# A two-layer graph network on one core: index lists held in SBUF and copied to their slots by ScalarE, edge data and keys loaded two chunks at a time

**Profile.** The page is one execution under the profiler, slowest core; times in us unless marked ns, Lnnn a source line. Parts: engine busy times, 40 slices in busy tenths (PEclk is TensorE's granted clock), DMA queues, the critical chain, the costliest instruction groups (busy, mean ns, idle before and its releaser), DMA issues.

```text
span 6173.5 us, 74403 instructions
## 1 busy us (share of the span) xinstructions
PE 3796.8 (62%) x19469; PEld 2515.1 (41%) x19563; DVE 2894.9 (47%) x6134; ACT 737.3 (12%) x2424; POOL 3085.7 (50%) x3210
## 2 busy tenths in 40 slices
PE   0064333335555556566577777787777778777778
PEld 0053223322222233222245455555555555555556
DVE  2098223234343343333355555555555555554555
ACT  0000000000000000000121222222222222222222
POOL 7602555554444545555454545555545545554553
PEclk9999555557777777777787878777877877877787
DMA  1001111110000000010010111111101101111110
GB/s 41 16 0 30 27 27 29 27 26 15 15 14 14 16 14 15 15 16 15 16 20 18 21 19 20 20 20 19 21 19 20 20 19 19 19 20 19 19 20 13
DMA packets 238296, 119.48 MB, mean 19 GB/s; under 512 B 148880, under 2 KB 226065, under 8 KB 238161
## 3 DMA queue, kind: packets, MB, share of 16 engines
q0 software_dynamic: 102528, 52.70, 5.9%
q1 hardware_dynamic: 124969, 48.99, 3.5%
q10 hardware_dynamic: 10768, 17.44, 0.8%
HBM read 113.94 MB, written 4.92 MB: 19 GB/s over the span
## 4 chain that ended last, share of the span: by engine, by line
PE 33%; another core or an unknown queue 33%; issue 15%; DVE 13%; DVEq 5%; ACT 2%; ACTq 0%
PE ps L729 12%; PE ps L610 9%; PE ps L717 6%; DVE acc_b L858 3%; PE ps L644 2%; DVE prod_a L962 2%; DVE prod_a L971 2%; DVEq L926 1%; PE ps L632 1%; DVEq L925 1%; ACT hid L546 1%; ACT q L558 1%; PE ps L676 1%; PE ps L763 1%
## 5 line engine op out<-in xcount | busy, mean ns | idle before, releaser
L431 POOL DMA_INDIRECT g<-table,idx x2980 | 2861.5, 960 | 2960.2 <-issue 906.5
L729 PE MATMUL ps<-w_s,hid 128*128 128x256 f32 x3328 | 1100.1, 481 | 423.1 <-ACT hid L546 319.2
L729 PEld LDWEIGHTS ps<-w_s,hid 128*128 128x128 f32 x3328 | 753.9, 238 | 986.9 <-issue 463.7
L921 DVE TENSOR_TENSOR acc_a<-acc_a,ps 33x68 f32 (+1 forms) x416 | 91.7, 220 | 1838.2 <-remote 1626.5
L644 PE MATMUL ps<-split_s,prod_a 128*128 128x512 bf16 x1674 | 625.3, 453 | 220.8 <-DVE prod_a L962 110.6
L546 ACT ACTIVATE hid<-ps,b_s 64x512 f32<-64x512 f32 x416 | 283.0, 680 | 2391.4 <-remote 1487.7
L717 PE MATMUL ps<-ef,w_s 32*64 32x512 f32 x832 | 537.9, 726 | 41.1 <-issue 39.4
L1152 DVE TENSOR_TENSOR prod_b<-ps,q 128x768 f32<-128x768 f32 x416 | 395.9, 952 | 344.4 <-remote 254.8
L1167 DVE TENSOR_REDUCE msg_b<-prod_b 128x128 f32<-128x1024 f32 x416 | 502.8, 1209 | 0.0
L610 PE MATMUL ps<-onehot,g 128*33 128x68 f32 x2880 | 280.3, 270 | 305.3 <-issue 201.7
L610 PEld LDWEIGHTS ps<-onehot,prod_a 128*128 128x128 f32 x3328 | 453.8, 211 | 34.4 <-issue 16.6
(11 more groups left out here) (127 smaller groups left out, 2755.2 us busy)
## 6 DMA issues: line engine op xcount, KB each, us to landing
g<-table,idx POOLq DMA_INDIRECT x2980
ef<-edge_t SPq DMA_DIRECT2D x208, 128.0 KB
ef<-src_rows ACTq DMA_DIRECT2D x27, 512.0 KB
prod_b<-src_rows SPq DMA_DIRECT2D x124, 64.0 KB
idx<-src_chunks SPq DMA_DIRECT2D x416, 4.0 KB
g<-x_rows,idx POOLq DMA_INDIRECT x224
sh<-sh_chunks SPq DMA_DIRECT2D x208, 16.0 KB
table<-hn ACTq DMA_DIRECT2D x5, 320.0 KB, 3.5
```

Of the source, the lines that this page charges most:

```text
L431: pool.indirect_dma_start(out=g[:, j, t, 0:FEAT], out_offset=None, in_=table, in_offset=bass.IndirectOffsetOnAxis(ap=idx[:, j, t:t + 1], a ...
L729: mm = pe.matmul(w_ps[h][:, t, :], hid[:, h, P * t:P * t + P], w2_s[:, :], start=True, stop=True)
```

**Starting point.**

| | before |
|---|---|
| time, median of 3 | 6167.56 us (6155.94 to 6192.51) |
| profiled execution | 6175.36 us, span 6173.5 us |
| TensorE (PE) busy | 3796.8 us, 62% |
| GpSimd (POOL) busy | 3085.7 us, 50% |
| VectorE (DVE) busy | 2894.9 us, 47% |
| ScalarE (ACT) busy | 737.3 us, 12% |
| granted TensorE clock, mean | 0.757 |
| DMA packets | 238296, of them 148880 under 512 B |

**Computes.**

```
h = relu(layernorm(x))
# layer 1
agg = segment_sum((h * rsqrt(deg_out))[src], dst) * rsqrt(deg_in)
x = x + relu(agg @ W + b)
h = relu(layernorm(x)); s, v = h[:, :8], h[:, 8:].reshape(n, 8, 3)
# layer 2, for every edge
w = (relu(edge_attr_32 @ W1 + b1) @ W2 + b2).reshape(e, 4, 8, 8)
m0 = 0.25 * ((s[src] * sh0) . w_000 + C110 * (v[src] . sh1) . w_110)
m1 = 0.25 * (s[src] * sh1) . w_011 + 0.25 * (v[src] * sh0) . w_101
out = segment_sum(concat(m0, m1), dst) + skip(s, v)
x = x + out
```

**Modification.** The whole list of sources (`src_all`) is held in SBUF, in space that is free at the time: `src_i` in the buffer that later holds the split table, `alone_i` at the end of `acc_b`, and `src_i` again in layer 2. ScalarE copies 8 columns of it to the slot `idx[:, j, :]` where SyncE loaded them from DRAM before; the copies stand at fixed places in ScalarE's program. Only the first four lists of layer 1 and the first four of layer 2 are still loaded from DRAM. Edge features, edge coefficients and keys are loaded for two chunks in one transfer. The host arrays are laid out for that.

```diff
+PAIRS = RING // 2
+ALONE = EARLY + RING * A_ITERS
...
-        dst_i, src_i, src_p, src_b, src_r = (acc_a[:, k * T_ALL:(k + 1) * T_ALL].bitcast(I32) for k in range(5))
+        dst_i, src_p, src_b, src_r = (acc_a[:, k * T_ALL:(k + 1) * T_ALL].bitcast(I32) for k in range(4))
+        src_i = split_s[:, :, :, :].rearrange("p a k w -> p (a k w)")[:, 0:2 * T_ALL].bitcast(I32)
+        alone_at = early_at + EARLY * TILES * FEAT
+        alone_i = acc_b[:, alone_at:alone_at + T_ALL - ALONE * TILES].bitcast(I32)
+        assert alone_at + T_ALL - ALONE * TILES <= ACC_W
...
+            sp.dma_start(alone_i, src_all[:, ALONE * TILES:]).then_inc(alone_in, 16)
...
-            def load0(i):
-                for j in range(RING):
-                    sp.wait_ge(gathered[j], GATH * (i + 1))
-                    sp.dma_start(idx[:, j, :], load_from(src_chunks, RING * i + RING + j)).then_inc(idx_in[j], 16)
-            def load_key(c, j):
-                row = src_rows[c:c + 1, MADE * P:] if isinstance(c, int) else src_rows[bass.ds(c, 1), MADE * P:]
-                sp.dma_start(keys[:, j, :], row.to_broadcast([P, P])).then_inc(keys_in[j], 16)
-            def load1(i, alone):
-                for j in range(RING):
-                    sp.wait_ge(gathered[j], landed1(i, alone))
-                    sp.dma_start(idx[:, j, :], load_from(src_chunks, RING * i + (EARLY + RING + j))).then_inc(idx_in[j], 16)
-                    if alone:
-                        sp.wait_ge(key_ready, number(i, j) + 1)
-                        load_key(RING * i + (EARLY + RING + j), j)
+            def load_keys(pair, p):
+                row = src_made[pair:pair + 1, :] if isinstance(pair, int) else src_made[bass.ds(pair, 1), :]
+                sp.dma_start(keys[:, 2 * p:2 * p + 2, :].rearrange("p j e -> p (j e)"),
+                             row.to_broadcast([P, 2 * P])).then_inc(keys_in[p], 16)
+            def next_keys(i):
+                for p in range(PAIRS):
+                    sp.wait_ge(key_ready, number(i, 2 * p + 1) + 1)
+                    load_keys(PAIRS * i + ((EARLY + RING) // 2 + p), p)
             def load_from(dram, c):
                 return dram[c] if isinstance(c, int) else dram[bass.ds(c, 1)].rearrange("a p k -> (a p) k")
-            with sp.Fori(0, EARLY_ITERS - 1) as i:
-                load0(i)
             sp.dma_start(early_src, src_rows[0:1, :].to_broadcast([P, CHUNK])).then_inc(early_src_in, 16)
-            load0(EARLY_ITERS - 1)
...
-            with sp.Fori(0, A_ITERS) as i:
-                load1(i, False)
             sp.wait_ge(added1, A_UNITS)
-            for j in range(RING):
-                load_key(EARLY + RING * A_ITERS + j, j)
+            for p in range(PAIRS):
+                load_keys(ALONE // 2 + p, p)
             with sp.Fori(A_ITERS, REG_ITERS - 1) as i:
-                load1(i, True)
+                next_keys(i)
             for j in range(RING):
                 sp.wait_ge(gathered[j], landed1(REG_ITERS - 1, True))
                 sp.dma_start(idx[:, j, :], src_chunks[j]).then_inc(idx_in[j], 16)
-                sp.dma_start(sh[:, j, :, :], sh_chunks[j].rearrange("p (t d) -> p t d", d=4)).then_inc(sh_in[j], 16)
+            def load_sh(pair, p):
+                sp.dma_start(sh[:, 2 * p:2 * p + 2, :, :].rearrange("p j t d -> p (j t d)"),
+                             load_from(sh_pairs, pair)).then_inc(sh_in[p], 16)
+            def load_ef(pair, p):
+                sp.dma_start(ef[64 * p:64 * p + 64, :], load_from(edge_pairs, pair)).then_inc(ef_in[p], 16)
+            for p in range(PAIRS):
+                load_sh(p, p)
+            sp.wait_ge(row_made, M_ALL)
+            sp.dma_start(src_i, src_all).then_inc(src_loaded, 16)
             sp.wait_ge(mid_ready, BLOCKS)
-            for j in range(RING):
-                sp.dma_start(ef[32 * j:32 * j + 32, :], edge_t[j]).then_inc(ef_in[j], 16)
+            for p in range(PAIRS):
+                load_ef(p, p)
             sp.wait_ge(rows_ready, 1)
             blocks2 = counter(sp, "sp_blocks2")
             with sp.Fori(0, ITERS - 1) as i:
                 final = final_blocks(sp, RING * i + (LOOK - 1))
-                for j in range(RING):
-                    c = RING * i + j
+                for p in range(PAIRS):
+                    c = RING * i + (2 * p + 1)
+                    pair = PAIRS * i + (PAIRS + p)
                     sp.wait_ge(hidden_psum, 2 * c + 2)
-                    sp.dma_start(ef[32 * j:32 * j + 32, :], load_from(edge_t, c + RING)).then_inc(ef_in[j], 16)
-                    sp.wait_ge(gathered[j], landed2(i))
-                    sp.dma_start(idx[:, j, :], load_from(src_chunks, c + RING)).then_inc(idx_in[j], 16)
+                    load_ef(pair, p)
                     sp.wait_ge(messages_ready, c + 1)
-                    sp.dma_start(sh[:, j, :, :].rearrange("p t d -> p (t d)"),
-                                 load_from(sh_chunks, c + RING)).then_inc(sh_in[j], 16)
+                    load_sh(pair, p)
...
-            def gather(i, table, iteration, free, tiles=TILES):
+            def gather(i, table, listed, count, free, tiles=TILES):
                 for j in range(RING):
-                    pool.wait_ge(idx_in[j], 16 * (iteration + 1))
+                    pool.wait_ge(listed[j], count)
...
-            gather(0, x_rows, 0, kept_four_before)
+            gather(0, x_rows, idx_in, 16, kept_four_before)
             with pool.Fori(1, EARLY_ITERS) as i:
-                gather(i, x_rows, i, kept_four_before)
+                gather(i, x_rows, idx_copied, i, kept_four_before)
...
+            def used_messages(c, j):
+                wait(pool, d_ready, c - RING + 1)
+            gather(0, table2, idx_in, 32, used_messages)
+            with pool.Fori(1, ITERS) as i:
+                gather(i, table2, idx_copied, i + (ITERS - 1), used_messages)
...
+            def copy_idx(table, c, j):
+                act.activation(idx[:, j, :], table[:, bass.ds(c * TILES, TILES)], ACT.Copy).then_inc(idx_copied[j], 1)
             def keep(i):
                 for j in range(RING):
                     act.wait_ge(gathered[j], GATH * (i + 1))
+                    copy_idx(src_i, RING * i + (RING + j), j)
...
-            with act.Fori(0, EARLY - 1) as e:
-                next_sources(e)
+            def next_idx(i, j, is_alone, table, first):
+                act.wait_ge(gathered[j], landed1(i, is_alone))
+                copy_idx(table, RING * i + (EARLY + RING + j - first), j)
+            with act.Fori(0, A_ITERS - 1) as i:
+                next_idx(i, 0, False, src_i, 0)
+                next_idx(i, 1, False, src_i, 0)
+                next_sources(2 * i)
+                next_idx(i, 2, False, src_i, 0)
+                next_idx(i, 3, False, src_i, 0)
+                next_sources(2 * i + 1)
+            act.wait_ge(alone_in, 16)
+            next_idx(A_ITERS - 1, 0, False, alone_i, ALONE)
+            next_idx(A_ITERS - 1, 1, False, alone_i, ALONE)
+            next_sources(EARLY - 2)
+            next_idx(A_ITERS - 1, 2, False, alone_i, ALONE)
+            next_idx(A_ITERS - 1, 3, False, alone_i, ALONE)
...
-            act.activation(acc_b[:, :], zero[:, :].to_broadcast([P, ACC_W]), ACT.Copy).then_inc(acc_b_clear, 1)
+            act.activation(acc_b[:, 0:alone_at], zero[:, :].to_broadcast([P, alone_at]), ACT.Copy).then_inc(acc_b_clear, 1)
...
-            with act.Fori(A_ITERS, REG_ITERS) as i:
+            with act.Fori(A_ITERS, REG_ITERS - 1) as i:
+                next_idx(i, 0, True, alone_i, ALONE)
+                next_idx(i, 1, True, alone_i, ALONE)
                 next_block(act, blocks1, final_blocks(act, RING * i + (EARLY + LOOK)), mid_block)
+                next_idx(i, 2, True, alone_i, ALONE)
+                next_idx(i, 3, True, alone_i, ALONE)
+            next_block(act, blocks1, final_blocks(act, RING * (REG_ITERS - 1) + (EARLY + LOOK)), mid_block)
+            act.wait_ge(idx_copied[RING - 1], ITERS - 1)
+            act.activation(acc_b[:, alone_at:], zero[:, :].to_broadcast([P, ACC_W - alone_at]), ACT.Copy).then_inc(acc_b_clear, 1)
...
+                if not (isinstance(i, int) and i + 1 >= ITERS):
+                    copy_idx(src_i, c + RING, j)
...
-            over_iterations(act, steps)
+            steps(0)
+            with act.Fori(1, ITERS - 2) as i:
+                steps(i)
+            steps(ITERS - 2)
+            steps(ITERS - 1)
...
-                    pe.wait_ge(ef_in[j], 16 * (i + 1))
+                    pe.wait_ge(ef_in[j // 2], 16 * (i + 1))
...
-                dve.wait_ge(keys_in[j], 16 * (load + 1))
+                dve.wait_ge(keys_in[j // 2], 16 * (load + 1))
...
+            dve.wait_ge(idx_copied[RING - 1], EARLY_ITERS + A_ITERS - 1)
...
+        "src_made": s.reshape(CHUNKS // 2, 2, CHUNK)[:, :, MADE * P:].reshape(CHUNKS // 2, 2 * P),
...
-        "edge_t": ea,
-        "sh_chunks": e4.reshape(CHUNKS, P, TILES * 4),
```

(42 more changed lines are left out.)

**After the run.** Change in run time: +0.29%.

| | before | with the change |
|---|---|---|
| time, median of 42 runs each | 6174.79 us (6115.04 to 6214.86) | 6193.37 us (6164.79 to 6216.31) |
| ratio, 95% interval | | 1.0029 (1.0017 to 1.0042) |
| span of the profiled execution | 6173.5 us | 6191.7 us |

The account below looks back on a forecast made before the run. The prediction took TensorE to bound layer 2, about half of the span. Its sum was 6168 us plus 7 us minus 15 us, giving 6160 us, with 6085 to 6240 us as the range.

Parts of the forecast that it names:

- no change as the likeliest case: Whole kernel: chance 0.4 of no change, against 0.32 for faster and 0.28 for slower.
- TensorE bounds layer 2; its matmuls wait for relu, which waits for TensorE: Layer 2, 3200 to 6100 us: matmuls wait almost only for ScalarE's relu, which waits for TensorE; layer is half the span.
- Every gather had landed in time, so an earlier one changes nothing: Layer 2: ScalarE's scaling never sat idle before a gathered chunk (0.0), so removing 662.9 us of list waits gains nearly nothing.
- The strongest rival: ScalarE's fixed order delays TensorE 0.3 us a chunk in layer 2, adding 60 to 70 us, ending at 6235; slower: 0.28.
- 0 to 15 us of copies on the path: ScalarE: about 400 copies near 0.21 us, some 85 us, half in layer 2; 0 to 15 us on the path.
- Fewer small transfers may take up to 30 us off: Loads: fewer small transfers gain up to 30 us through steadier gathers and fewer SyncE stops.
- Paired loads asked for early enough: Paired loads: asked for about two chunks ahead instead of three, some 29 us, enough for 256 KB.
- layer 1 free of waits for lists: Layer 1: GpSimd waited for VectorE's onehots (226.9 and 497.7 us) and the table (271.4 us), not for lists.
- stops of the counting stage as before: Counting stage: VectorE waits 41.46 us between steps beside the gathers; the stage keeps its gathers and so its stops.

**Why the prediction was wrong, and what the 0.3% is.**

The forecast was 6160 us, 8 us under the time before, with 6085 to 6240 us as the range and no change as the likeliest case. The time is 6193.37 us, inside the range, but against 42 runs of the kernel before it is 0.29% slower (1.0017 to 1.0042) and not 0.1% faster. That the size came out small owes something to luck: the forecast had nothing of what the moved gathers cost, which alone came to 0.83%, more than the whole change.

**The main cause.** The change takes GpSimd's wait for index lists out of layer 2 (662.9 us of waits between 3200 and 6100 us, none after). GpSimd then gathers as soon as VectorE has freed a slot, and its gathers fall on other moments of TensorE's and VectorE's work. That alone is slower: with the lists asked for one chunk earlier by SyncE, and neither a copy on ScalarE nor a paired load in the kernel, it took 1.0083 (1.0053 to 1.0112) of the time before, some 40 to 50 us. The paired loads alone cost nothing (0.999, 0.9966 to 1.0014), three more copies a chunk on ScalarE brought 1.0066 (1.0036 to 1.0096) where 1.010 or more was due, and with seven of eight gathers left out the changed kernel was not slower than the kernel before with the same cut (9.59 and 9.73 us a chunk, one trace each, the granted clock 0.95 and 0.93). The loss needs the gathers. What is shown is that earlier lists alone bring it; by which moments of the gathers it comes is argued and not shown.

**"TensorE bounds layer 2; its matmuls wait for relu, which waits for TensorE."** This was the step that failed, and with it the nothing that the forecast put on earlier gathers. The two waits were read as a bound, though TensorE was busy only 2232 of the 2900 us; two engines that wait for each other are no bound. With seven of eight gathers left out a chunk takes 9.59 us instead of 14.82, TensorE is busy 99%, and ScalarE's "remote" waits, 1346.0 us from 3200 to 6100 us with the change, are gone. A third of layer 2 goes with those gathers. While gathers follow each other 0.30 us apart, what waits for TensorE goes on late: with all gathers the relu started more than 5 us after the recorded end of its own matmuls, and ScalarE was idle over 5 us, 61 times before and 73 times with the change; the longest delays were 24.9 and 17.2 us, and the waits often ended 2 to 3 us after the last gather; with one gather of eight it never started more than 0.16 us after it. The granted clock (matmuls of 483 ns, 414 without the gathers) goes with only some 0.9 of the 5.2 us a chunk. The page said it in two figures that I passed over: "remote" as what ended most of ScalarE's idle time, and "issue" ahead of matmuls that wait for nothing.

The Trainium skill, in "Perfetto Trace Analysis", section "Summary: the profiler window per engine type", says that TensorE's end is estimated and that the propagation of its semaphore is not in the record. The trace agrees that a recorded end does not tell when a reader can go on: with the change, a relu that began at 4470.43 us after 15.82 us of "remote" waiting needs matmuls whose record ends at 4453.42 us. Such a record is no proof that TensorE was done. Whether the matmul or its signal was late, no run here tells.

**"Every gather had landed in time, so an earlier one changes nothing."** The first half is right: the scaling that uses a gathered chunk had 0.0 us of idle time before and after. The conclusion was not. A gather that nobody waits for still goes with stops of the others, so its moment counts; earlier lists alone took 1.0083 of the time before where the forecast had nothing. Whether GpSimd's issuing or the gathers' own traffic does it was not taken apart. How much the moment can be worth shows at both ends: with lists later than before, so that all gathers come in runs of 16 and still none is late for its reader, the time was 1.0608 (1.0575 to 1.0641), and with a wait half way through each chunk's gathers 0.9794 (0.9767 to 0.982). The strongest rival that the forecast named, ScalarE's order holding up TensorE by 0.3 us a chunk, was not the one that came true.

**"0 to 15 us of copies on the path."** Not contradicted: 1 to 8 us for one copy a chunk by the middle of the ratios, from the kernel with four of them, compared across chips, where the intervals allow nothing to 16 us. One copy took 195 ns for the 210 that the forecast took.

**"Fewer small transfers may take up to 30 us off."** Not seen: the pairs by themselves moved the time by -0.1%, with zero inside the interval, though packets fell by 35% over the whole change. It was a credit of 15 us in the sum without a row behind it, and it made the forecast a gain; without it the sum would have ended at 6175 us, 7 us over the time before that the forecast started from.

**Paired loads asked for early enough, layer 1 free of waits for lists, stops of the counting stage as before.** These held: pairs alone took 0.999, layer 2 starts at 3099.0 us for 3102.2, and VectorE waits 41.46 us beside the gathers of the counting stage with the change as before.

**What stays open.** The changed kernel cost 1.0029 over 42 runs and 1.0059 (1.0036 to 1.0083) beside others on one chip, early lists alone 1.0083 on another. Whether the rest of the change gives back part of the loss is not settled by intervals that touch. Nor is it known what it is in a run of gathers that holds up TensorE or its signals. The Trainium skill, in "Runtime: NRT & Kernel Launch", section "Instruction fetch mechanics", has taken branches that leave the fetched window wait for a DMA fetch, which would fit a TensorE that is idle without a semaphore. Against it the trace with the change counts only 12 and 20 instruction packets in the whole span, for 204 stops of over 2 us in layer 2; no run here tells more:

```profile
q8 instruction: 12, 0.20, 0.0%
q14 instruction: 20, 0.16, 0.0%
```

And the number of long runs of gathers does not by itself order the kernels: before had 46 of 16 or 24, the changed one 37 of 15 or 16 and more runs of 8 (124 for 84). Where in the ring of four chunks they fall may count too, and was not taken apart.

**What to carry to other kernels.**

Before an engine is called the bound, ask why it is idle for the rest: "remote" and "issue" ahead of instructions that wait for nothing can be stops from outside, and leaving the suspected neighbour's work out once prices them in a single run. A wait on an engine off the critical path is not free to remove if that engine's bursts disturb others; removing it moves the bursts. With indirect DMAs issued by GpSimd, look at how many follow each other without a pause, and try a wait that breaks them up before making their inputs arrive earlier; here one such wait took 164 us off.

**What the runs showed of the hardware.**

- While indirect DMAs of GpSimd (0.94 us each, 0.30 us between them) followed each other, engines that waited for TensorE went on late, 2 to 3 us after the last of them in many runs: the relu up to 17.2 us after the recorded end of its matmuls with the change and 24.9 us before, and at most 0.16 us after it with one gather of eight. Stops of VectorE and ScalarE together came on average to 4.0 to 4.5 us in a run of 8 gathers and to some 11 to 12 us in a run of 15 or 16.
- In most runs of 15 or 16 gathers of the changed kernel TensorE is recorded at one short matmul in some 2 us, from about 10 us into the run until 2 to 3 us after its end; before the change that was rare in runs of 16 (5 stretches in 38 runs). In the counting stage, where gathers go on for 300 us, VectorE waits 41 to 43 us at a time.
- The mean granted clock was 0.95 of full speed, mostly the upper of its two levels (2.4 GHz), where TensorE was busy 99% of a stretch of 1900 us, and 0.78, a mix of both levels (1.2 and 2.4 GHz), where it was busy 78% of 2900 us. The matmul of 128x256 took 414 and 483 ns.
- Packets fell from 238296 to 154265 and the time did not follow.
